# Score stacks of an attention kernel used over 128 rows of the matmul array instead of 49 and 50

### Which function is being tuned?

```python
q, k, v = heads(layernorm(x) @ q_w.T + q_b), heads(ctx @ k_w.T + k_b), heads(ctx @ v_w.T + v_b)
attn = einsum('bhqd,bhkd->bhqk', q, k) * 16 ** -0.5 + bias      # bias (1, 16, 128, 128)
attn = where(mask, -inf, attn)                                  # mask over the keys of a batch
probs = softmax(attn)
x = x + tanh(g_xattn) * (concat(probs @ v) @ o_w.T + o_b)
x = x + tanh(g_ffn) * moe(layernorm(x))                         # 2 shared experts, 8 routed, top 2
```

### What was edited?

`scores` and `scores_t` both span more rows: 0 to 126 and 0 to 127. The row of the maximum moves from 49 to 127. The rows between are zero in both stacks: VectorE clears buffers 0 and 1 and GpSimd buffer 2 at the start. A clear writes the whole stack, so the constant rows of a buffer are written after it, ahead of its first keys. The row of constants lies in another buffer, and the statistics of batches 8 to 15, formerly in two parts, are taken in one, later.

```diff
--- before.py
+++ after.py
@@ -38,7 +38,7 @@
 PICK_STEP, EXP_STEP, RANK_STEP, SLOT_STEP, ROUTE_STEPS = 14, 15, 43, 49, 58
 MASK_Q, MASK_K = 60000.0, -60000.0
 MAX_CLAMP = 60000.0
-ROW_MASK, ROW_MAX = 48, 49
+ROW_MASK, ROW_MAX = 48, P - 1
 FILL = 7
 PRE = (1, 3, 5, 7, 9, 11, 13, 14, 15)
 N1 = len(PRE)
@@ -178,7 +178,7 @@
         qkbias = carve([4], F32, 4)
         mrow_raw = carve([S], U8, 1)
         mrow16 = carve([S], F16, 2)
-        const_row = prob_lo[3].rearrange("p a b -> p (a b)").rearrange("p (a b) -> p a b", a=2)
+        const_row = hlo[0].rearrange("p (a b) -> p a b", a=2)
 
         pb = [es.enter_context(nc.psum_tensor(f"bank{i}", [P, 512], F32)) for i in range(8)]
         psT, psP, psC, psS = pb[0], pb[1], pb[2], pb[3]
@@ -199,7 +199,8 @@
         const_in = sem("const_in")
         late_const_in = sem("late_const_in")
         const_rows = sem("const_rows")
-        rows_const = sem("rows_const")
+        cleared = sem("cleared")
+        cleared_last = sem("cleared_last")
         idents = sem("idents")
         stage_in = [sem(f"stage_in{n}") for n in range(3)]
         stage_hi = sem("stage_hi")
@@ -455,11 +456,22 @@
                 sp.wait_ge(ql_ready, 2 * n + 2)
                 sp.dma_start(q_scr[n % 2].rearrange("s (c p) t -> p s c t", p=P), qp).then_inc(q_out, 16)
 
+            def const_rows_of(b):
+                if b < 2:
+                    sp.wait_ge(cleared, 2 * b + 2)
+                else:
+                    sp.wait_ge(cleared_last, 2)
+                for t, at, k, ready in ((KS, ROW_MAX, 1, ks_in), (QS, ROW_MASK, 0, qs_in)):
+                    sp.dma_start(t[b][at:at + 1], const_row[0:1, k, :].unsqueeze(1).to_broadcast([1, NH, 2 * S]))\
+                        .then_inc(ready[b], 16)
+
             def stack_keys(n):
                 b = n % 3
                 if n >= 3:
                     sp.wait_ge(st_mm, 8 * (n - 3) + 8)
                 sp.wait_ge(k_out, 16 * n + 16)
+                if n < 3:
+                    const_rows_of(b)
                 for j, part in enumerate((0, 1, 0)):
                     sp.dma_start(KS[b][HD * j:HD * j + HD],
                                  k_scr[n % 2, part].rearrange("(h d) t -> d h t", d=HD)).then_inc(ks_in[b], 16)
@@ -484,10 +496,6 @@
 
             load_ctx(0)
             load_stage(0, attw[0])
-            sp.wait_ge(const_rows, 2)
-            for t, at, k in [(t, ROW_MASK, 0) for t in QS] + [(t, ROW_MAX, 1) for t in KS]:
-                sp.dma_start(t[at:at + 1], const_row[0:1, k, :].unsqueeze(1).to_broadcast([1, NH, 2 * S]))\
-                    .then_inc(rows_const, 16)
             load_stage(1, attw[1])
             load_ctx(1)
             for dst, src in ((obr, ob.partition_broadcast(P)), (graw[:, 0:1], g_att.partition_broadcast(P)),
@@ -499,7 +507,7 @@
             sp.dma_start(m_scr, mrow16[0:B, :]).then_inc(mask_out, 16)
             keys_out(0)
             sp.wait_ge(mask_out, 16)
-            sp.wait_ge(rows_const, 16 * 6)
+            sp.wait_ge(const_rows, 2)
             stack_keys(0)
             queries_out(0)
             stack_queries(0)
@@ -687,6 +695,8 @@
                 G.memset(t.rearrange("p b h e -> p (b h e)"), 0.0).then_inc(const_rows, 1)
             context_low(2)
             pool.wait_ge(setup_dve, 4)
+            for t in (KS[2], QS[2]):
+                G.memset(flat(t).bitcast(F32), 0.0).then_inc(cleared_last, 1)
             route_constants()
             context_low(3)
 
@@ -1103,8 +1113,8 @@
             def scores(i, b, k):
                 n = 4 * b + k
                 if n == 0:
-                    pe.wait_ge(qs_in[i % 3], 48 * (i // 3 + 1))
-                    pe.wait_ge(ks_in[i % 3], 64 * (i // 3 + 1))
+                    pe.wait_ge(qs_in[i % 3], 48 * (i // 3 + 1) + 16)
+                    pe.wait_ge(ks_in[i % 3], 64 * (i // 3 + 1) + 16)
                 bank = bank_s(8 * i + n)
                 if i or n >= 7:
                     pe.wait_ge(mx_ready, 8 * i + n)
@@ -1115,8 +1125,8 @@
                 else:
                     mm(bank[:, :], ident16[:, :], bq_f[:, bass.ts(k, 512)], start=True, stop=False, skip_group_check=True)
                 for h in range(QUAD):
-                    last = mm(bank[:, bass.ts(h, S)], QS[i % 3][0:ROW_MASK + 1, QUAD * k + h, bass.ts(b, S)],
-                              KS[i % 3][0:ROW_MASK + 1, QUAD * k + h, bass.ts(b, S)], start=False, stop=True,
+                    last = mm(bank[:, bass.ts(h, S)], QS[i % 3][0:ROW_MAX, QUAD * k + h, bass.ts(b, S)],
+                              KS[i % 3][0:ROW_MAX, QUAD * k + h, bass.ts(b, S)], start=False, stop=True,
                               skip_group_check=True)
                 last.then_inc(s_mm, 1)
 
@@ -1696,7 +1706,13 @@
                                        scalar=gates[:, 1:2], in1=both, op0=ALU.mult, op1=ALU.add).then_inc(fill_added, 1)
 
 
+            def clear_stack(t):
+                V.memset(flat(t).bitcast(F32), 0.0).then_inc(cleared, 1)
+
+
             scale2 = float(HD)
+            clear_stack(KS[0])
+            clear_stack(QS[0])
             x_stats(0, 4)
             dve.wait_ge(stats_done, 4)
             ln_variances(0, 4, scale2)
@@ -1717,11 +1733,12 @@
             ln_variances(4, 4, scale2)
             q_low(0)
             ln_scales(2, 4, 4)
-            x_stats(8, 5)
+            clear_stack(KS[1])
             v_low(0)
             xn_low(1)
+            clear_stack(QS[1])
             k_low(1)
-            x_stats(13, 3)
+            x_stats(8, 8)
             dve.wait_ge(stats_done, 16)
             ln_variances(8, 8, scale2)
             q_low(1)
```

### What did one profiled run look like?

The page is one execution under the profiler, slowest core; times in us unless marked ns, Lnnn a source line. Parts: engine busy times, 40 slices in busy tenths (PEclk is TensorE's granted clock), DMA queues, the critical chain, the costliest instruction groups (busy, mean ns, idle before and its releaser), DMA issues.

```text
span 949.2 us, 24695 instructions
## 1 busy us (share of the span) xinstructions
PE 880.0 (93%) x9090; PEld 723.4 (76%) x9091; DVE 546.6 (58%) x1223; ACT 478.0 (50%) x892; POOL 412.7 (43%) x425
## 2 busy tenths in 40 slices
PE   4768899999999999899789999999999999999994
PEld 3446657777777777667678888889999999999973
DVE  4636775676766676665668666564444444444431
ACT  4657787878787887766323332423332233233221
POOL 3135554555555554455205777203333333333332
PEclk9857778999999999998989999999999999999998
DMA  7875645444444332102304767643334443333332
GB/s 235 182 198 158 158 114 113 125 125 121 116 115 125 91 74 59 30 13 70 111 1 152 251 234 255 196 165 63 63 66 67 67 65 57 62 63 65 52 52 23
DMA packets 101063, 103.20 MB, mean 109 GB/s; under 512 B 9168, under 2 KB 91696, under 8 KB 100976
## 3 DMA queue, kind: packets, MB, share of 16 engines
q1 hardware_dynamic: 79808, 66.82, 26.8%
q0 software_dynamic: 16096, 28.75, 14.5%
q10 hardware_dynamic: 5072, 6.43, 2.3%
HBM read 56.26 MB, written 45.52 MB: 107 GB/s over the span
## 4 chain that ended last, share of the span: by engine, by line
PE 84%; DMA 6%; DVE 3%; issue 2%; ACT 2%; SPq 1%; POOL 0%; ACTq 0%; POOLq 0%
PE bank L1446 9%; PE bank L1447 9%; PE bank L1448 9%; PE bank L1487 4%; PE bank L1489 4%; PE bank L1490 4%; PE bank L1118 4%; PE bank L1066 4%; PE bank L1143 4%; PE bank L1245 3%; PE bank L1185 3%; PE bank L1247 2%; PE bank L1246 2%; PE bank L1100 2%; PE bank L1159 2%
## 5 line engine op out<-in xcount | busy, mean ns | idle before, releaser
L1446 PE MATMUL bank<-arena 128*128 128x256 f16 x800 | 218.7, 273 | 5.4 <-DVE arena L1886 5.4
L1447 PE MATMUL bank<-arena 128*128 128x256 f16 x800 | 218.7, 273 | 0.0
L1448 PE MATMUL bank<-arena 128*128 128x256 f16 x800 | 218.7, 273 | 0.0
L745 POOL DMA_INDIRECT out<-arena x71 | 110.2, 1553 | 231.1 <-ACT arena L1021 215.5
L627 POOL TENSOR_TENSOR arena<-arena 128x512 f16<-128x512 f32 x128 | 136.6, 1067 | 134.2 <-ACT arena L834 133.6
L1904 DVE TENSOR_TENSOR arena<-arena,bank 128x512 f32<-128x512 f32 x107 | 73.5, 687 | 164.5 <-PE bank L1448 143.7
L1033 ACT ACTIVATE arena<-bank 128x512 f32<-128x512 f32 x107 | 63.9, 598 | 197.7 <-PE bank L1448 188.7
L1623 DVE TENSOR_REDUCE arena<-bank 128x4 f32<-128x512 f32 x128 | 88.1, 689 | 111.1 <-PE bank L1118 110.8
L1487 PE MATMUL bank<-arena 128*128 (+1 forms) x400 | 109.0, 273 | 0.0
L1489 PE MATMUL bank<-arena 128*128 (+1 forms) x400 | 109.0, 273 | 0.0
L1490 PE MATMUL bank<-arena 128*128 (+1 forms) x400 | 109.0, 273 | 0.0
(11 more groups left out here) (209 smaller groups left out, 2024.9 us busy)
## 6 DMA issues: line engine op xcount, KB each, us to landing
stage<-wall SPq DMA_DIRECT2D x22, 512.0 KB, 4.3
xslots<-pad_row POOLq DMA_DIRECT2D x10, 1040.0 KB, 6.9
arena<-xslots SPq DMA_DIRECT2D x32, 260.0 KB, 3.2
arena<-xrows SPq DMA_DIRECT2D x25, 256.0 KB, 4.2
arena<-k_scr SPq DMA_DIRECT2D x48, 128.0 KB, 4.0
arena<-q_scr SPq DMA_DIRECT2D x48, 128.0 KB, 5.3
arena<-ctxT SPq DMA_DIRECT2D x16, 256.0 KB, 3.5
k_scr<-arena SPq DMA_DIRECT2D x16, 256.0 KB, 2.6
```

The costliest lines, as they stand in the source:

```text
L745: G.indirect_dma_start(out, bass.IndirectOffsetOnAxis(ap=tile_id[:, t, w:w + 1], axis=0), ysb[p][:, w, :], None, compute_op=ALU.add).then_ ...
L1446: mm(o, hi, xh[1 + p][:, c, :], start=(c == 0), stop=False)
L1447: mm(o, hi, xl[1 + p][:, c, :], start=False, stop=False)
L1448: last = mm(o, lo, xh[1 + p][:, c, :], start=False, stop=(c == C - 1))
```

### How fast was the old version?

| what | before |
|---|---|
| median of 3 runs | 952.66 us (950.79 to 953.34) |
| the profiled execution's own time | 950.94 us |
| its span | 949.2 us |
| PE busy | 880.0 us, 93% |
| VectorE, ScalarE, GpSimd busy | 58%, 50%, 43% |
| PE's share of the chain that ended last | 84% |
| mean granted TensorE clock | 0.95 |

### What did the forecast say?

TensorE was taken as the bound once the fill work has joined, its clock already whole there. From 952.7 us, 7 for the clock and 0.5 for the start were taken off: about 945 us, range 934 to 954.

### Faster or slower?

New time over old: 0.9719, so faster.

The changed kernel takes 924.95 us, the median of 4 runs (921.9 to 928.78), against 951.79 us before (4 runs, 950.79 to 953.34). The ratio is 0.9719, 95% interval 0.9675 to 0.9763. That is 26.8 us less, where 7.5 were forecast and 934 us was the lower end of the range.

What follows compares the result with a forecast made beforehand.

Steps and rivals of the forecast that it cites:

- a score matmul over more rows: Score matmuls of every pair: 230 ns each over 49 rows, 128 columns still streamed over 128 rows, own cost unchanged.
- TensorE as the bound at full clock: From 160 to 180 us: TensorE busy 20.00 of 20 us at granted clock 1.00, so only the clock could change.
- Part of the low clock: From 60 to 160 us: unused score rows partly cause 53 us at 1.2 GHz; full rows recover 18 to 26 us.
- the 6 to 8 net of the forecast: From 60 to 160 us: 9 to 13 us won by clock, 3 to 5 taken back for ScalarE and PE waits.
- Clears and start together: At the start: four VectorE clears mostly in waits, splits no longer behind the statistics; net 0 to 1 us won.
- the 2.4 estimated: At the start: each VectorE clear of 2,048 f32 words takes 2.4 us, from a 1,024-element split of 1.22 us.
- The clears on GpSimd: At the start: the GpSimd clears fall in that engine's idle time.
- The strongest way to the other side: Clock ignores used rows; fourth clear and row transfers delay first scores 2.5 us: 955 us; chance of slower 0.10.

### Why was the prediction wrong?

The direction was right; the main term of the gain was missing.

The main cause of the 26.8 us is this: TensorE waits about 0.1 us each time it passes between a matmul over at most 64 rows and one over more than 64. The 1,024 score matmuls stand in 256 quartets of 49 or 50 rows among matmuls of 128 rows, with 486 such passages in the trace. What shows it: with scores over 63 and 64 rows the ratio to the kernel before was 1.003, with 65 and 66 rows 0.974 (930.1 us against 953.6), with 127 and 128 rows 0.972; and with every other matmul of half the quartets narrow, so that fewer matmuls were narrow but the passages about as many as before (512), the time was 957.0 us. At full clock, from 200 to 400 us, TensorE was busy 198.3 us before and 188.2 after; with 25.5 and 23.7 us a pair of batches that is 25.3 and 22.3 us a pair, 3.0 us less for about 30 passages.

What the wait consists of can be seen in the weight loads. Behind a passage the load of the next weights starts 4 ns before its own matmul at the median of the 486; with 127 rows it starts 107 ns before it, while the matmul ahead still runs. The Trainium skill, TensorEngine Tiling (Array Packing), section Key Properties, says that changing the tiling mode drains TensorE. The traces agree if a matmul over at most 64 rows counts as a mode of half the array, with 0.09 to 0.11 us a change; no run shows the mode itself.

Point by point:

- The prediction let a score matmul over more rows still stream 128 columns, expected nothing of its own cost to change, and so put no gain from TensorE's work at full clock into its sum: this is the step that failed. Of the matmul in itself it is true: four in a row span 0.39 us with 49, 63, 65 or 127 rows. The Trainium skill, TensorE: Matmul & The Clock Gate, section LDWEIGHTS (loading the stationary operand), says that the columns and not the rows set the time of a weight load; the traces agree, 94 ns median over 49 rows and 96 over 127. But in the prediction a matmul was costed by itself, and the cost lay between it and its neighbour. It could have been read before the change: the 512-column bias matmul needs 512 / 2.4 GHz = 0.213 us, and the scores behind it started 0.30 us after it in the trace of the kernel before.
- The prediction had TensorE as the bound at full clock, with nothing to change there. The first half held (20.00 us busy of 20 from 160 to 180 us), the second did not: the waits at the passages are counted as busy, as the record of the bias matmul, 0.38 us long, reaches over the 0.30 us. The stretch at full clock gave the larger part: 8 pairs took 189.2 us instead of 204.1, 14.8 us less.
- Part of the low clock was to come from the scores' unused rows, and full rows were to bring 18 to 26 us of it to the full clock. Low clock from 60 to 160 us fell from 53 to 31 us, 22 us less, and to 30 us in a second trace. The size was well guessed. But it paid little: the kernel with 65 rows, which has no passages either, had 48 us at the low clock, and over the first six pairs or so (from the first to the 12th clamp of the row maxima, of which each pair has two) it lost only 3.3 us to the full change, 133.8 against 130.5. At that rate, 3.3 us for 17, the 22 us are worth about 4 us, an estimate, against the 6 to 8 net of the forecast. Every execution with 127 rows had a higher clock than every one with 65: mean granted clock 0.962 to 0.976 in ten, against 0.950 to 0.958 in four, and 0.927 to 0.961 in 36 of the kernel before. How the clock depends on the rows stays open: with only the first scores at 49 rows it was low for 34 us from 60 to 160 us, yet 0.949 to 0.962 over the whole.
- Clears and start together were to win 0 to 1 us. With the rows left at 49 and 50 the rest of the change made no difference that can be told (ratio 1.001, 0.997 to 1.005). The first clamp of the row maxima came at 42.3 and 40.5 us in the two traces of the changed kernel, at 39.2 before, so the start rather loses 1 to 3 us. A clear on VectorE took 1.76 us (2.14 us from the start of the first to that of the second), not the 2.4 estimated. The clears on GpSimd were put at nothing, but two VectorE operations took 2.3 us instead of 0.17 while they ran (last section).
- The strongest way to the other side was a clock that ignores the rows, with 955 us. That is the time of 49 or 63 rows with all the rest of the change, 955.6 and 954.7 us, beside 953.6 and 950.9 us of the kernel before. But it is not the clock that decides between the two outcomes: with 65 rows the kernel took 930.1 us, although its clock was low for 48 us from 60 to 160 us, against 53 before.

Why not all of it came through: at full clock 3.0 us of TensorE's busy time went from each pair, but only 1.85 us of the pair's time. TensorE, never idle from 200 to 400 us before for more than 1.7 us in all, now waits 12 us there. The longest of its waits in that stretch of the changed kernel (line, whom for, us in total, times, longest):

```profile
PE bank L1195 <- DVE arena L1616: 3.6, 7, 0.5
PE bank L1128 <- ACT bank L838: 3.6, 4, 1.5
PE bank L1229 <- DVE arena L1682: 1.4, 1, 1.4
```

These are waits for VectorE's low parts (L1616), ScalarE's copy of the bias into the score bank (L838) and VectorE's low part of the router rows (L1682): other engines now set part of the beat.

### What carries over to other kernels?

In this kernel, small matmuls of at most 64 rows between full ones cost twice: 0.1 us to go in and 0.1 us to come out. Each is as much as two 128-column matmuls, which start 0.055 us apart. Group them so that few passages are left (with half of the passages gone the kernel took 936.6 us), or pad the contraction with zero rows past 64 (65 did nearly as well as 127). Cost a matmul by the distance between starts, with its neighbours, and hold it against columns divided by the granted clock; a busy share of 100% says nothing about such gaps. Look also when its weight load starts: one that begins with its own matmul was not loaded ahead.

### What did the hardware show unexpectedly?

The wait at the passage depends on the border between 64 and 65 rows and not on how empty the array is: 0.30 us from bias to scores with 49 rows, 0.31 with 63, 0.21 with 65 and 0.21 with 127.

Two small VectorE operations of 128 x 8 elements, 0.17 and 0.16 us in the kernel before, took 2.3 us while GpSimd cleared its two stacks. VectorE in order of time in the changed kernel, then GpSimd:

```profile
28.13 0.17 DVE L1591 TENSOR_TENSOR ln_tmp<-stats 128x8 f32<-128x8 f32 x1
28.33 2.31 DVE L1592 TENSOR_SCALAR mean<-mean 128x8 f32<-128x8 f32 x1
28.41 2.23 DVE L1592 TENSOR_TENSOR ln_tmp<-ln_tmp 128x8 f32<-128x8 f32 x1
30.70 0.17 DVE L1593 SCALAR_TENSOR_TENSOR ln_tmp<-ln_tmp 128x8 f32<-128x8 f32 x1
```

```profile
27.06 3.55 POOL L699 MEMSET arena<- 128x2048 f32 x2
```

Both ended at 30.64 us, GpSimd's second clear at 30.61. It was so in all seven traces with the clears (1.8 to 2.6 us); in the other six they ended 0.03 us after the last of some small GpSimd clears that follow the two without a gap. The kernel before has a smaller case: the same two operations over 128 x 4 elements took 0.81 and 0.73 us at 7.4 us and ended at 8.19, while GpSimd's clearing of another buffer ended at 8.17. No run moved the clears of the stacks from GpSimd, so that they are the cause is inferred from these coincidences.
